# Attention and experts in one kernel: four pieces of work moved in the engines' queues

**Profiler page.** How to read it: one execution, slowest core, us unless ns; L and a number is a source line. 1 busy time by engine, 2 the same in 40 slices (tenths; PEclk the granted TensorE clock), 3 DMA queues, 4 the chain that set the end, 5 groups by cost and what they waited for, 6 DMA issues and landing times. The chain is left out here.

```text
span 741.1 us, 15967 instructions
## 1 busy us (share of the span) xinstructions
PE 628.5 (85%) x5142; PEld 424.8 (57%) x5142; DVE 494.1 (67%) x1368; ACT 397.4 (54%) x1189; POOL 397.2 (54%) x417
## 2 busy tenths in 40 slices
PE   4689999898999998998898899688499999998760
PEld 3245455464465464464464465377488888887650
DVE  4675775857468867457968557347777777777756
ACT  4366667657646666746655555425255555554320
POOL 0755454656633656533568677415177777773340
PEclk9789999999999999999999899979699999999995
DMA  7136232452321311011121221112144434373214
GB/s 244 42 89 147 90 119 80 124 124 90 100 65 65 97 58 64 37 58 44 71 75 54 80 91 46 49 33 46 26 94 103 93 91 89 92 194 70 63 42 146
DMA packets 95081, 62.71 MB, mean 85 GB/s; under 512 B 59940, under 2 KB 77492, under 8 KB 94870
## 3 DMA queue, kind: packets, MB, share of 16 engines
q1 hardware_dynamic: 88918, 50.27, 24.3%
q0 software_dynamic: 6080, 11.41, 5.1%
HBM read 20.08 MB, written 20.16 MB: 54 GB/s over the span
## 5 line engine op out<-in xcount | busy, mean ns | idle before, releaser
L726 ACT ACTIVATE p_sb<-pair,row_max 128x128 f32<-128x128 f32 (+3 forms) x256 | 132.5, 526 | 47.6 <-DVE row_max L921 47.3
L921 DVE TENSOR_REDUCE row_max<-pair 128x2 f32<-128x256 f32 (+3 forms) x128 | 105.0, 821 | 67.5 <-PE pair L580 67.0
L1270 POOL TENSOR_TENSOR raw<-raw,rope 128x512 f32<-128x512 f32 x64 | 92.4, 1443 | 83.5 <-DMA rot_s<-raw 83.3
L1275 POOL TENSOR_TENSOR qk<-raw,rot_s 128x512 f32<-128x512 f32 x64 | 83.5, 1304 | 99.5 <-PE pair L580 71.4
L1332 POOL DMA_INDIRECT yk<-vo,row_now x94 | 95.8, 1019 | 56.5 <-DVE vo L1171 28.9
L577 PE MATMUL pair<-qk 64*128 64x384 f32 (+3 forms) x512 | 108.5, 502 | 4.1 <-DVE vo L897 4.1
L431 PE MATMUL pair<-vo,p_sb 128*128 128x128 f16 x376 | 73.6, 230 | 36.2 <-DVE pt_all L1205 34.9
L592 PE MATMUL turned<-ident,p_sb 128*128 128x128 f32 x640 | 97.2, 283 | 3.6 <-ACT pt_all L733 2.2
L592 PEld LDWEIGHTS turned<-ident,p_sb 128*128 128x128 f32 x640 | 74.0, 144 | 26.4 <-issue 7.4
L805 ACT ACTIVATE rot_s<-pair,b_now 128x128 f32<-128x128 f32 x184 | 52.4, 367 | 67.4 <-PE pair L433 67.3
L608 PE MATMUL bank<-pt_all,vo 128*64 128x256 f32 (+3 forms) x512 | 76.0, 439 | 12.3 <-ACT pt_all L735 11.4
(11 more groups left out here) (194 smaller groups left out, 1183.9 us busy)
## 6 DMA issues: line engine op xcount, KB each, us to landing
rot_s<-raw SPq DMA_DIRECT2D x128, 128.0 KB, 2.0
xg<-fw SPq DMA_DIRECT2D x14, 384.0 KB, 3.8
stage<-in_w SPq DMA_DIRECT2D x16, 256.0 KB, 3.0
fw<-in_w SPq DMA_DIRECT2D x16, 256.0 KB, 3.2
ot<-yk SPq DMA_DIRECT2D x8, 256.0 KB, 3.7
qk<-yk SPq DMA_DIRECT2D x8, 256.0 KB, 4.7
xg<-in_spare SPq DMA_DIRECT2D x2, 752.0 KB, 7.7
vo<-xg SPq DMA_TRANSPOSE x94
```

The costliest lines, as they stand in the source:

```text
L726: A(p_sb[i][a][:, 0:n], pair[i % 2][:, a, 0:n], ACT.Exp, bias=row_max[u % 2][:, k:k + 1], scale=-1.0, accum_out=row_sum[u % 2][:, k:k + 1] ...
L921: v.tensor_reduce(row_max[u % 2][:, 2 * i:2 * i + 2], pair[i % 2][:, :, 0:(i + 1) * 128], axis=AX.X, op=ALU.min).then_inc(maxed, 1)
L1270: g.tensor_tensor(raw[m][:, :], raw[m][:, :], rope[:, 0, :], ALU.mult).then_inc(cos_done, 1)
L1275: g.tensor_tensor(qk[:, u % 2, m, :], raw[m][:, :], rot_s[m][:, :], ALU.add).then_inc(rot_sum, 1)
```

**Timings so far.**

| | before |
|---|---|
| median of 3 runs | 747.01 us (741.99 to 748.26) |
| profiled execution | 742.93 us, span 741.1 us |
| TensorE (PE) busy | 628.5 us, 85% |
| VectorE (DVE) busy | 494.1 us, 67% |
| ScalarE (ACT) busy | 397.4 us, 54% |
| GpSimd (POOL) busy | 397.2 us, 54% |

**Task.**

```python
h = _layernorm(x) * (1 + ca) + sa
x = x + ga * attention(h)
h = _layernorm(x) * (1 + cb) + sb
x = x + gb * experts(h)

# attention, per head
q, k = _rope(x @ wq.T + bq, x @ wk.T + bk)
v = x @ wv.T + bv
scores = jnp.where(causal, -jnp.inf, jnp.einsum('bhqd,bhkd->bhqk', q, k))
attn = jax.nn.softmax(scores / math.sqrt(DK), axis=-1)
out = jnp.einsum('bhqk,bhkd->bhqd', attn, v) @ wo.T + bo
```

**Patch.** Four moves; nothing that is computed changes. In ScalarE's queue, the copy of transposed tiles stands ahead of the exponentials in step 2 also (it was so in step 0 only). Value jobs 5 to 7 of a sequence (the "second" value job of a step, `slot_b`) are copied out of PSUM by VectorE in place of ScalarE. VectorE's reciprocal of the row sums moves from step 2 to step 1. GpSimd's halves of 1/sum stand between q's and k's rope, where they stood after both.

```diff
@@ scalar: job_on_act
-                elif kind == "v":
+                elif kind == "v" and job[2] < 5:
@@ scalar: loop over steps
-                if i and u < UNITS:
+                if i % 2 and u < UNITS:
                     exps(u, i)
                 if 0 <= g - LAG < STEPS:
                     evacuate(g - LAG)
-                if i == 0 and u < UNITS:
+                if i % 2 == 0 and u < UNITS:
                     exps(u, i)
@@ vector: job_on_dve
+                elif kind == "v":
+                    t, part = divmod(job[2], 2)
+                    dve.wait_ge(mid_ready, JOB_AT[job])
+                    v.tensor_scalar(vo[job[1] % 2][:, part * 4:part * 4 + 4, t, :], bank[0][:, :].rearrange("p (g d) -> p g d", g=4),
+                                    1.0 / WS, None, ALU.mult).then_inc(mid_free, 1)
@@ vector: loop over steps
-                if job:
+                if job and job[0] != "v":
                     job_on_dve(job)
-                if i == 2 and u:
+                if i == 1 and u:
                     invert(u - 1)
...
-                if slot_b(u, i) and slot_b(u, i)[0] in ("logc", "ln1"):
+                if slot_b(u, i) and slot_b(u, i)[0] in ("logc", "ln1", "v"):
                     job_on_dve(slot_b(u, i))
@@ gpsimd: loop over units
                     if u + 2 < UNITS:
                         rotated(u + 2, m)
-                    if u and m:
-                        inverse_parts(u - 1)
                     if b and (hp, m) == (3, 0):
                         rows_low(b - 1)
+                    if u and m == 0:
+                        inverse_parts(u - 1)
```

**After the run.**

| | before | after |
|---|---|---|
| median of 4 runs | 745.81 us (741.99 to 748.26) | 723.51 us (720.06 to 726.0) |
| profiled execution's span | 741.1 us | 718.2 us |
| PE / DVE / ACT / POOL busy, us | 628.5 / 494.1 / 397.4 / 397.2 | 619.2 / 503.7 / 392.8 / 400.2 |

What follows compares the result with a forecast made beforehand. TensorE was taken to bound attention and lose time in a few queue waits; 11.4 + 9.3 + 3.3 = 24 us at most, about 60% or some 14 us kept, gave 733 us, range 722 to 746.

Steps and rivals of the forecast that it cites:

- TensorE is the bound in attention, and its waits are the gain: Attention, 40 to 480 us: TensorE busy in 93.15 of 100 us, losing time in a few in-order queue waits.
- The 12 us given for a unit: Attention, about 40 to 480 us: one unit of two heads was said to run about every 12 us.
- The copy fits into ScalarE's idle time and doesn't delay the exponentials: ScalarE's last-tile copy: its 0.60 us fall into 0.99 us of idle time; the value product's 11.4 us of waits go.
- The feared loss: ScalarE waits for transposes, VectorE for value products; exponentials slip 0.6 us in most of 32 units, about 755 us; slower: 0.08.
- The halves come some 3 us sooner and cover every wait for them: GpSimd's halves of 1/sum: 9.3 us in 5 waits, up to 3.0, covered by coming a rope sum and product earlier.
- Value copies on VectorE are worth half of 6.6 us: TensorE's 7 waits for ScalarE's value copies: nine copies move, delaying VectorE's next row maximum about 0.6 us each; 3.3 us counted.
- The terms add up, and of 24 us some 14 stay: TensorE's waits in attention: 11.4 + 9.3 + 3.3 = 24 us at most, of which some 14 us stay.
- the three waits: TensorE's waits for ScalarE's last-tile copy (11.4 us), GpSimd's halves of 1/sum (9.3 us) and ScalarE's value copies (6.6 us).
- the 60%: Share of the 24 us expected to stay, as TensorE running ahead 0.8 us a unit meets row maxima and exponentials sooner.

**Why the kernel became faster, and where the prediction was off.**

**Main cause.** Two moves, made together: ScalarE's copy of transposed tiles ahead of the exponentials, and GpSimd's halves of 1/sum ahead of k's rope. With these two alone the kernel took 724.93 us, against 743.86 us before on that chip (ratio 0.9738, 0.9705 to 0.9770), nearly the whole change's 0.9716 (0.9675 to 0.9757). Neither does it alone: the copy alone 0.9912, the halves alone 0.9968 with an interval that holds 1. By the ratios that is 6.5 and 2.4 us against 19.5 together, so some 10.6 us come only where both are made. With the halves put back into the whole change it took 731.99 us (0.9869), with the copy put back 734.85 (0.9890). The same shows in TensorE's idle time in attention, in one profiled execution of each: the copy alone took 7.1 us off it, the halves alone added 2.1, and both together took off 11.8.

**The mechanism.** In a unit (a sequence and a pair of heads), TensorE meets two rendezvous in turn: the "n" job in step 1, which spreads 1/sum over a tile and needs the halves, and the value product in step 3, which needs ScalarE's last copy. Behind each lies a path over other engines, as the program and the timelines show it. The first runs from the scores of step 3 of the unit before over q's rope sum, k's product and k's sum on GpSimd to the halves; the second over the rope product and the row maximum on VectorE and the exponentials on ScalarE to the copy. If TensorE gets past one of them sooner, it waits longer elsewhere. With the halves alone, 9.3 us of waits at the "n" job fell to nothing, and three other waits of TensorE (for the last tiles' copy, for value copies, for the transposes' tile) rose by 10.7. With the copy alone, 11.4 us at the value product went, and the waits for the halves rose from 9.3 to 11.2. In one unit of the last sequence, the way from one value product to the next took 17.22 us before, 16.74 with the copy alone, 15.92 with the halves alone and 12.49 with both; of the 4.7 us between the first and the last, 2.6 are idle time of TensorE and 2.2 busy time, at a granted clock of 0.80 before and 0.96 with both. The Trainium skill's page "PSUM — Partial Sum Buffer", section "Engine vs sequencer instructions", says that ScalarE's, VectorE's and GpSimd's queues are "strict FIFO". The trace agrees: with the halves alone, ScalarE sat idle for 1.82 us before exponentials, and for most of that time tiles whose transposes had ended stood behind them in its queue, uncopied.

**What the prediction said, point by point.**

- *TensorE is the bound in attention, and its waits are the gain.* Right. From the first value product to the last, its idle time fell by 14.6 us and the length by 20.0. The 12 us given for a unit is short: the first 24 took 13.7 us each on average before.
- *The copy fits into ScalarE's idle time and doesn't delay the exponentials.* Right: in a unit after, the copy starts 1.10 us ahead of the exponentials, which still wait 0.51 us for their row maximum. The feared loss (exponentials late in most units, 755 us) did not come.
- *The halves come some 3 us sooner and cover every wait for them.* Right in what it was for: none of 9.3 us was left. The 3 us themselves were not measured.
- *Value copies on VectorE are worth half of 6.6 us.* The waits fell as counted, from 6.6 to 3.4 us in the whole change. What that is worth in time is not settled: alone the move gave 6.3 us by the ratio, on top of the two others about 1.6 (0.9738 to 0.9716, and these intervals overlap).
- *The terms add up, and of 24 us some 14 stay.* The total of idle time removed came out as forecast, 14.6 us: 23.9 us of the three waits went, and other waits of TensorE grew by some 10. The reason given, that TensorE meets the row maxima and exponentials sooner, fits the largest of them: the transposes waited 5.4 us in place of 0.8 for their tile, at the longest 2.6 us behind exponentials that had themselves waited 2.93 us for a row maximum. But no working stood behind the 60%, so the size is luck. That each wait is a gain of its own did not come out: as single moves, 11.4 us of waits gave 6.5, and 9.3 us gave 2.4 or nothing.
- *What was left out of the sum:* TensorE was taken to be at full granted clock, as read from one stretch (195 to 295 us), so the gain was to be idle time only; its busy time was put at no change. In the last sequence the granted clock was 0.92 before and 0.98 after, and TensorE was busy for 79.67 us there before and for 75.09 after, with the same matmuls. Over all of attention its busy time fell by 5.3 us (382.99 to 377.64). That, and 2.9 us at the start and in the expert stage (which was to shift only), fill the gap between 14.6 and the 22.9 us of the spans. The forecast was 733 us, the measurement 723.51, near the lower end of the range. These clocks are from one profiled execution each, with 0.940 and 0.952 over the whole run; over 19 other executions of the kernel before it lay between 0.933 and 0.956, over four of the changed kernel between 0.942 and 0.952. So how much of the clock's part the change brings, and how much is chance of the pair, is open.

**What stays open.** Whether the better clock in the last sequence follows from the waits. Where the halves come late, matmuls at half clock follow the wait (scores of 0.92 us took 1.65). Over one profiled execution each, the granted clock of that sequence was 0.91 with the copy alone and 0.94 with the halves put back, but 0.98 with the value copies alone, which keep 10.9 us of waits for the halves. No value copy runs in the last sequence, so the higher clock there is no direct work of that move; and in the expert stage, whose instructions no move touches, the granted clock was 0.89 before and 0.91 after, too. No run separated the clock from the waits. Nor is it explained why the value copies alone gave 6.3 us: in that profiled execution attention was 6.0 us shorter, of which only 2.5 were idle time of TensorE, since its other waits rose, and 3.5 busy time, most of it in the last sequence (75.43 us in place of 79.67).

**What to carry to other kernels.**

Where an in-order engine is the bound and meets several other engines once in each round, as here, do not take its waits as independent: take one away and look for it at the next meeting before counting it as gained. Follow each wait back to what it shares with the others; moves that look worthless alone (here 0.3%) can be what the next one needs, so try the waits of one round together. And read the granted clock in every stretch that the sum speaks of, not in one.

**What the runs showed of the hardware.**

VectorE's rope product of 128x512 f32 (two SBUF inputs) takes 0.68 us in its short cases and up to 2.41 after; in the page its mean rose from 921 to 1021 ns, and the products longer than 1 us rose from 15 of 64 to 23 (23 with the halves alone too, 18 with the copy alone). What decides, in nearly all cases, is which of VectorE and GpSimd began first. Two cases of the kernel before:

```profile
225.41 1.27 POOL L1270 TENSOR_TENSOR raw<-raw,rope 128x512 f32<-128x512 f32 x1 [4.23 <-DMA rot_s<-raw]
225.59 1.64 DVE L888 TENSOR_TENSOR rot_s<-rot_s,rope 128x512 f32<-128x512 f32 x1
...
251.33 0.69 DVE L888 TENSOR_TENSOR rot_s<-rot_s,rope 128x512 f32<-128x512 f32 x1 [0.26 <-DMA rot_s<-raw]
251.38 1.78 POOL L1270 TENSOR_TENSOR raw<-raw,rope 128x512 f32<-128x512 f32 x1 [0.49 <-DMA rot_s<-raw]
```

In 22 of the 64 a GpSimd product or sum of two tensors was already running, with more than 0.14 us to go, and each time VectorE's ended 0.54 to 0.56 us behind it. In nine, VectorE began 0.04 to 0.11 us ahead of GpSimd's rope product: VectorE's took 0.69 us, and GpSimd's 1.71 to 1.79 in place of 1.27. The rope product is in the path to the row maximum, so GpSimd's schedule reaches TensorE by way of VectorE. The Trainium skill's page "SBUF — State Buffer", section "Who interferes with whom", says that a VectorE instruction with two SBUF inputs contends with a GpSimd instruction that reads SBUF. The trace agrees with that. The page also says that issue order decides which of the two blocks; by the recorded starts the trace agrees in the 31 cases above. Four products with the halves alone look otherwise: one was recorded from 425.42 for 2.40 us, and GpSimd's only from 425.99 to 427.27, yet VectorE's ended 0.55 us behind it. In all four GpSimd was already busy with an indirect DMA (here 425.00 to 425.96); whether that is what held VectorE up, no run here shows.
